# One normalisation batch for each chunk, two frames of the first chunk normalised by ScalarE, and a new order of instructions

### What does this kernel compute?

```python
x = x + dynamic_conv(gn(x), W_weight)          # 5 taps over time, causal, inside a clip of 8 frames
x = x + conv3x3(quantise(gn(x)), weight) + bias
# dynamic_conv: logits = W_weight (4 heads x 5 taps) . channels, softmax over the 5 taps,
#               out[t] = sum over k of weight[k] * in[t - 4 + k], one weight for each head, pixel and frame
# quantise:     clip(round(v / step), -n, n - 1) * step, with a step and n for each group of 16 channels
```

### What was edited?

The first step gets one batch for each chunk, eight in place of five. The statistics of chunk 7 and its moments are issued after the convolution has begun. Frames 2 and 3 of chunk 0 are normalised by ScalarE, frames 0 and 1 by VectorE as before. The programs of TensorE, ScalarE, GpSimd and VectorE are put in a new order throughout, and the counts in the waits follow from it. The diff, cut to the constants, the part ahead of the convolution, and chunk 7's batch (the convolution's own order is left out; its total of 288 matmuls stays):

```diff
-BATCHES = [[(0,), (1,), (2, 3), (4, 5), (6, 7)],
+BATCHES = [[(0,), (1,), (2,), (3,), (4,), (5,), (6,), (7,)],
            [(0,), (1,), (2,), (3,), (4,), (5,), (6,), (7,)]]
 
 
-ROWS_BEFORE_MOMENTS = [[0, 0, 0, 1, 2], [2, 4, 5, 5, 6, 7, 8, 8]]
-MOMENTS_BEFORE_MOMENTS = [[(0, 0), (1, 0), (2, 0), (3, 0), (4, 0)], [(5, 0), (5, 1), (5, 2), (5, 3), (5, 4), (5, 5), (5, 6), (5, 7)]]
-
-MOMENTS_BEFORE_TURN = [(3, 0), (4, 0), (5, 1), (5, 1), (5, 2), (5, 4), (5, 5), (5, 6)]
-
-NORMALISED_BY_VECTOR = [(0, 0), (0, 1), (0, 2), (0, 3)]
+ROWS_BEFORE_MOMENTS = [[0, 0, 0, 0, 1, 1, 2, 6], [2, 4, 5, 5, 7, 7, 8, 8]]
+MOMENTS_BEFORE_MOMENTS = [[(0, 0), (1, 0), (2, 0), (3, 0), (4, 0), (5, 0), (6, 0), (7, 4)], [(7, 0), (7, 1), (7, 2), (7, 3), (8, 4), (8, 5), (8, 6), (8, 7)]]
+
+MOMENTS_BEFORE_TURN = [(4, 0), (6, 0), (7, 1), (7, 1), (7, 2), (7, 4), (8, 4), (8, 6)]
+
+NORMALISED_BY_VECTOR = [(0, 0), (0, 1)]
...
 pe.wait_ge(warm_ready, 1)
-keep_warm(8, first_bank)
+keep_warm(4, first_bank)
 tap_weight_transpose()
+keep_warm(5, first_bank)
+moments(0, 0)
+keep_warm(6, first_bank)
+moments(0, 1)
 keep_warm(1, first_bank)
-moments(0, 0)
+small_transposes()
+keep_warm(1, first_bank)
+token_logits(0, 0, 4)
+moments(0, 2)
+keep_warm(2, first_bank)
+weight_transposes(0)
+keep_warm(1, first_bank)
+weight_transposes(1)
+weight_transposes(2)
 keep_warm(3, first_bank)
-small_transposes()
-keep_warm(2, first_bank)
-moments(0, 1)
-keep_warm(3, first_bank)
-token_logits(0, 0, 2)
+moments(0, 3)
 keep_warm(1, first_bank)
-token_logits(0, 2, 4)
-keep_warm(4, first_bank)
-moments(0, 2)
-weight_transposes(0)
-keep_warm(3, first_bank)
-weight_transposes(1)
-keep_warm(2, first_bank)
 token_logits(1, 0, 1)
 keep_warm(1, first_bank)
 token_logits(1, 1, 2)
+keep_warm(2, first_bank)
+token_logits(1, 2, 4)
 turn_probabilities(0)
-token_logits(1, 2, 4)
-keep_warm(2, first_bank)
-weight_transposes(2)
-keep_warm(2, first_bank)
-moments(0, 3)
-keep_warm(1, first_bank)
+keep_warm(3, first_bank)
+moments(0, 4)
 spread_tap(0, 0)
 spread_tap(0, 1)
 keep_warm(3, conv_ps[1][:])
-spread_tap(0, 2)
 count_fitting()
 keep_warm(2, conv_ps[1][:])
-token_logits(2, 0, 1)
+moments(0, 5)
+token_logits(2, 0, 4)
+keep_warm(2, conv_ps[1][:])
+spread_tap(0, 2)
+keep_warm(3, conv_ps[1][:])
 turn_probabilities(1)
-token_logits(2, 1, 2)
 spread_tap(0, 3)
+moments(0, 6)
+spread_tap(1, 0)
+spread_tap(1, 1)
 keep_warm(1, conv_ps[1][:])
-token_logits(2, 2, 3)
-keep_warm(1, conv_ps[1][:])
-token_logits(2, 3, 4)
-keep_warm(2, conv_ps[1][:])
-spread_tap(1, 0)
-moments(0, 4)
-keep_warm(1, conv_ps[1][:])
-spread_tap(1, 1)
+token_logits(3, 0, 4)
+moments(1, 0)
+keep_warm(5, conv_ps[1][:])
+turn_probabilities(2)
+spread_tap(1, 2)
 pe.wait_ge(general_ready, 1)
 is_general = pe.value_load(general[:], min_val=0, max_val=1)
-keep_warm(1, conv_ps[1][:])
-moments(1, 0)
-keep_warm(4, conv_ps[1][:])
-spread_tap(1, 2)
-token_logits(3, 0, 1)
-turn_probabilities(2)
-token_logits(3, 1, 2)
 spread_tap(1, 3)
-token_logits(3, 2, 4)
 keep_warm(1, conv_ps[1][:])
 spread_tap(2, 0)
+keep_warm(1, conv_ps[1][:])
 spread_tap(2, 1)
-keep_warm(1, conv_ps[1][:])
-convolve(8)
+convolve(6)
...
+spread_tap(5, 0)
+moments(0, 7)
+convolve(1)
...
 squared_means(0, 1)
 squared_means(0, 2)
+normalise(0, 2, 4)
 exponentials(0)
+squared_means(0, 3)
 high_weights(0)
+normalise(1, 0, 1)
 high_parts(0)
-normalise(1, 0, 4)
+normalise(1, 1, 2)
 high_weights(1)
-squared_means(0, 3)
+normalise(1, 2, 4)
+high_weights(2)
+normalise(2, 0, 1)
+squared_means(0, 4)
 take_rows(0)
-high_weights(2)
+exponentials(1)
+normalise(2, 1, 2)
+squared_means(0, 5)
+own_tap(0, 0, 2)
+high_parts(1)
+normalise(2, 2, 3)
+own_tap(0, 2, 4)
+normalise(2, 3, 4)
+normalise(3, 0, 1)
+squared_means(0, 6)
+normalise(3, 1, 2)
+exponentials(2)
+take_rows(1)
+normalise(3, 2, 3)
+high_parts(2)
+normalise(3, 3, 4)
+own_tap(1, 0, 3)
+squared_means(1, 0)
 mean_and_bias(0)
-exponentials(1)
-normalise(2, 0, 1)
-own_tap(0, 0, 3)
-high_parts(1)
-own_tap(0, 3, 4)
-normalise(2, 1, 3)
-take_rows(1)
-normalise(2, 3, 4)
-normalise(3, 0, 2)
-squared_means(0, 4)
-normalise(3, 2, 4)
-own_tap(1, 0, 1)
-exponentials(2)
-own_tap(1, 1, 2)
-normalise(4, 0, 1)
-squared_means(1, 0)
-own_tap(1, 2, 3)
-normalise(4, 1, 2)
-high_parts(2)
+normalise(4, 0, 2)
 own_tap(1, 3, 4)
-normalise(4, 2, 3)
 take_rows(2)
+exponentials(3)
 scaled(0, 0, 2)
 quantise(0, 0)
...
 inverse_deviation(0, 0)
 shift(0, 0)
+inverse_deviation(0, 1)
+step_power()
+shift(0, 1)
+limit_power()
 fixed_zeros()
-step_power()
-limit_power()
-inverse_deviation(0, 1)
-shift(0, 1)
-selection()
 inverse_deviation(0, 2)
 shift(0, 2)
+selection()
 inverse_deviation(0, 3)
+inverse_deviation(0, 4)
+shift(0, 3)
+shift(0, 4)
 add_tap(0, 0)
 add_tap(0, 2)
 add_tap(0, 3)
-shift(0, 3)
+inverse_deviation(0, 5)
+shift(0, 5)
...
 add_tap(2, 3)
 inverse_deviation(1, 1)
+inverse_deviation(0, 6)
 scale(1)
 shift(1, 1)
...
+inverse_deviation(0, 7)
+shift(0, 7)
...
+averaging_matrix()
 warm_zeros()
-averaging_matrix()
 statistics(0, 0, 0)
 statistics(0, 0, 1)
 squared_means(0, 0)
-tap_weights()
 expanded_rows()
 statistics(0, 1, 0)
 negative_mean(0, 0)
 negative_square(0, 0)
+tap_weights()
 deviation_squares(0, 0)
 variance(0, 0)
 statistics(0, 1, 1)
 statistics(0, 2, 0)
 statistics(0, 2, 1)
+normalise(0, 0, 1)
 negative_mean(0, 1)
-normalise(0, 0, 2)
+normalise(0, 1, 2)
+negative_square(0, 1)
+statistics(0, 3, 0)
+deviation_squares(0, 1)
 small_columns()
-negative_square(0, 1)
-normalise(0, 2, 3)
-deviation_squares(0, 1)
-normalise(0, 3, 4)
-statistics(0, 3, 0)
+deviation(0)
+variance(0, 1)
 statistics(0, 3, 1)
 taps_maximum(0)
-variance(0, 1)
+negative_mean(0, 2)
 shifted_logits(0)
+negative_square(0, 2)
 statistics(0, 4, 0)
 taps_sum(0)
-negative_mean(0, 2)
+deviation_squares(0, 2)
 sum_reciprocal(0)
-negative_square(0, 2)
-deviation(0)
+variance(0, 2)
 probabilities(0)
-deviation_squares(0, 2)
 statistics(0, 4, 1)
+negative_mean(0, 3)
 low_parts(0)
+negative_square(0, 3)
 low_weights(0)
-variance(0, 2)
+deviation_squares(0, 3)
 statistics(0, 5, 0)
-statistics(0, 5, 1)
+low_weights(1)
+variance(0, 3)
 quantisation_constants()
 taps_maximum(1)
-low_weights(1)
+low_weights(2)
 shifted_logits(1)
-low_weights(2)
-negative_mean(0, 3)
-deviation(1)
+statistics(0, 5, 1)
+negative_mean(0, 4)
 taps_sum(1)
-negative_square(0, 3)
+negative_square(0, 4)
 sum_reciprocal(1)
-deviation_squares(0, 3)
+deviation_squares(0, 4)
+probabilities(1)
+variance(0, 4)
+statistics(0, 6, 0)
+low_parts(1)
+negative_mean(0, 5)
 product(0, 0)
-probabilities(1)
-variance(0, 3)
-statistics(0, 6, 0)
-general_flag()
-low_parts(1)
+negative_square(0, 5)
 product(0, 1)
 statistics(0, 6, 1)
+taps_maximum(2)
+deviation_squares(0, 5)
+shifted_logits(2)
+variance(0, 5)
 product(0, 2)
-statistics(0, 7, 0)
-statistics(0, 7, 1)
-taps_maximum(2)
+taps_sum(2)
+deviation(1)
+sum_reciprocal(2)
 product(0, 3)
-shifted_logits(2)
+probabilities(2)
+negative_mean(0, 6)
+negative_square(0, 6)
+low_parts(2)
+general_flag()
+statistics(1, 0, 0)
+deviation_squares(0, 6)
+statistics(1, 0, 1)
+variance(0, 6)
 product(1, 0)
-negative_mean(0, 4)
-statistics(1, 0, 0)
-negative_square(0, 4)
-statistics(1, 0, 1)
-deviation_squares(0, 4)
-taps_sum(2)
-variance(0, 4)
-sum_reciprocal(2)
-probabilities(2)
+deviation(2)
 negative_mean(1, 0)
 negative_square(1, 0)
 deviation_squares(1, 0)
 variance(1, 0)
...
+statistics(0, 7, 0)
...
+statistics(0, 7, 1)
...
+negative_mean(0, 7)
+taps_sum(6)
+sum_reciprocal(6)
+negative_square(0, 7)
+product(5, 1)
+deviation_squares(0, 7)
+probabilities(6)
 product(5, 2)
+low_parts(6)
```

More of the change, by code:

```diff
@@ L461, in _ @@
             spread_tap(2, 1)
-            keep_warm(1, conv_ps[1][:])
-            convolve(8)
+            convolve(6)
             spread_tap(2, 2)
-            convolve(4)
-            token_logits(4, 0, 2)
+            convolve(1)
+            token_logits(4, 0, 1)
             turn_probabilities(3)
-            token_logits(4, 2, 3)
             convolve(1)
+            token_logits(4, 1, 3)
+            convolve(1)
+            token_logits(4, 3, 4)
+            convolve(2)
             spread_tap(2, 3)
-            token_logits(4, 3, 4)
@@ L472, in _ @@
-            convolve(1)
+            moments(1, 1)
             spread_tap(3, 0)
-            convolve(1)
-            moments(1, 1)
             convolve(2)
             spread_tap(3, 1)
-            convolve(7)
+            convolve(14)
             spread_tap(3, 2)
-            convolve(6)
[L481 to L494, removed]
-            convolve(3)
[L496 to L538, removed]
+            token_logits(5, 0, 1)
+            turn_probabilities(4)
+            token_logits(5, 1, 2)
@@ new lines, in _ @@
+            convolve(3)
+            token_logits(5, 2, 3)
+            spread_tap(3, 3)
+            moments(1, 2)
+            convolve(1)
+            token_logits(5, 3, 4)
+            convolve(1)
+            spread_tap(4, 0)
+            convolve(4)
+            spread_tap(4, 1)
+            convolve(11)
```

(312 more changed lines are left out.)

### What does the profiler show before the change?

How to read it: one execution, slowest core, us unless ns; L and a number is a source line. 1 busy time by engine, 2 the same in 40 slices (tenths; PEclk the granted TensorE clock), 3 DMA queues, 4 the chain that set the end, 5 groups by cost and what they waited for, 6 DMA issues and landing times.

```text
span 100.7 us, 1925 instructions
## 1 busy us (share of the span) xinstructions
PE 92.9 (92%) x600; PEld 82.8 (82%) x603; DVE 79.6 (79%) x228; ACT 59.0 (59%) x153; POOL 62.8 (62%) x81
## 2 busy tenths in 40 slices
PE   5997998998599999999999999999999999999960
PEld 1345776484298999999999999999999999999950
DVE  1489999999988999999779986899879899322220
ACT  0400297798969879978690899353627638182000
POOL 5217665297098978899789799779977870410000
PEclk9999999999999999999999999999999999999999
DMA  2999940000000000202220022002010412220122
GB/s 31 301 332 377 336 138 3 7 0 0 0 0 3 3 7 0 80 0 86 80 80 0 7 80 80 3 0 85 31 50 0 137 32 80 83 83 24 59 80 80
DMA packets 8785, 7.19 MB, mean 71 GB/s; under 512 B 431, under 2 KB 8644, under 8 KB 8772
## 3 DMA queue, kind: packets, MB, share of 16 engines
q1 hardware_dynamic: 8592, 6.91, 21.7%
q10 hardware_dynamic: 180, 0.11, 0.4%
HBM read 3.81 MB, written 3.21 MB: 70 GB/s over the span
## 4 chain that ended last, share of the span: by engine, by line
PE 67%; DVE 18%; DMA 5%; POOL 3%; ACT 2%; issue 1%; SPq 0%; DVEq 0%; POOLq 0%
PE conv_ps L358 50%; PE tap_ps L348 9%; DVE st L998 6%; PE front_ps L317 5%; DMA x_sb<-in_x_dram 5%; POOL x_sb L868 3%; PE turn_ps L330 2%; DVE w_lo L1146 2%; DVE g_sb L1046 1%; ACT u_int L616 1%; PE turn_ps L299 1%; DVE rc L1068 1%; DVE x_sb L1096 1%; DVE front_ps L1073 1%; DVE parts L1080 1%
## 5 line engine op out<-in xcount | busy, mean ns | idle before, releaser
L358 PE MATMUL conv_ps<-q,w_hi 128*128 128x364 f32 (+1 forms) x144 | 48.7, 338 | 0.2 <-ACT q L626 0.2
L358 PE MATMUL conv_ps<-q,w_lo 128*128 128x364 f32 (+1 forms) x144 | 48.5, 337 | 0.0
L868 POOL TENSOR_TENSOR x_sb<-x_sb,prod 128x784 f32<-128x784 f32 (+3 forms) x26 | 38.6, 1486 | 6.5 <-DVE prod L1096 4.4
L358 PEld LDWEIGHTS conv_ps<-q,w_hi 128*128 128x128 f32 x144 | 27.3, 189 | 0.2 <-ACT q L626 0.2
L358 PEld LDWEIGHTS conv_ps<-q,w_lo 128*128 128x128 f32 x144 | 27.3, 189 | 0.0
L820 POOL TENSOR_TENSOR rstd<-ve,neg_half 128x4 f32<-128x4 f32 (+1 forms) x13 | 15.1, 1161 | 16.2 <-DVE ve L1034 16.2
L1096 DVE TENSOR_TENSOR prod<-g_sb,tap_ps 128x784 f32<-128x784 f32 (+3 forms) x28 | 22.0, 786 | 0.5 <-ACT tap_ps L635 0.2
L616 ACT ACTIVATE u_int<-x_sb,sh,scl 128x196 int32<-128x196 f32 x32 | 16.2, 557 | 7.3 <-POOL sh L837 7.3
L998 DVE BATCH_NORM_STATS2 st<-x_sb 128x6 f32<-128x392 f32 x32 | 17.4, 566 | 2.1 <-DMA x_sb<-in_x_dram 1.9
L1117 DVE SCALAR_TENSOR_TENSOR x_sb<-conv_ps,bias_mean,x_sb 128x196 f32<-128x196 f32 x32 | 11.8, 409 | 8.3 <-PE conv_ps L358 8.3
L348 PE MATMUL tap_ps<-rows,sel 128*128 128x392 f32 (+1 forms) x64 | 17.7, 355 | 0.3 <-issue 0.3
(11 more groups left out here) (72 smaller groups left out, 77.9 us busy)
## 6 DMA issues: line engine op xcount, KB each, us to landing
x_sb<-in_x_dram SPq DMA_DIRECT2D x8, 392.0 KB, 6.7
out_dram<-x_sb SPq DMA_DIRECT2D x15, 196.0 KB, 2.5
wc_raw<-in_L_conv_weight_dram SPq DMA_DIRECT2D x1, 576.0 KB, 6.8
out_dram<-x_sb SPq DMA_DIRECT2D x1, 98.0 KB, 1.9
out_dram<-x_sb ACTq DMA_DIRECT2D x1, 98.0 KB, 2.1
wd_raw<-in_L_conv_W_weight_dram ACTq DMA_DIRECT2D x1, 10.0 KB
delta_row<-in_L_conv_delta_dram ACTq DMA_DIRECT2D x1, 0.0 KB
coded_row<-in_L_conv_coded_dram ACTq DMA_DIRECT2D x1, 0.0 KB
```

The lines of the kernel that those rows point to most:

```text
L358: return pe.matmul(o, weights[:, dy * KS + dx, :], q[:, pair, r0 + dy - 1:r1 + dy - 1, c0 + 2 * (dx - 1):c1 + 2 * (dx - 1)], **flags)
L868: pool.tensor_tensor(xs, xs, product_buffer(c, j)[:, f * PX:CW], ALU.add).then_inc(added, 1)
```

### How long did it take before?

| | |
|---|---|
| three runs, us | 102.02, 106.86, 109.68 (median 106.86) |
| profiled execution, us | 102.44 |
| its span, us | 100.7 |
| TensorE matmuls busy, us (share) | 92.9 (92%) |
| VectorE busy | 79.6 (79%) |
| GpSimd busy | 62.8 (62%) |
| ScalarE busy | 59.0 (59%) |
| TensorE share of the chain that ended last | 67% |

### What did the forecast say?

VectorE's crowded program was taken to set the convolution's start, and that the end. Starting 0.7 us earlier, less 0.1 us for chunk 7's moments, nets about 0.6 of 102.4 us: 101.8 us, range 100.2 to 106.5 us.

### Faster or slower?

Run time went up by 2.3%.

The change made the kernel slower: ratio of the times after to the times before 1.0229, 95% interval 1.0190 to 1.0267, so whether by more than 2% stays open.

The account below looks back on a forecast made before the run.

Parts of the forecast that it names:

- The end moves with the start of the convolution: TensorE from 30.78 to 97.3 us: hardly pauses, so the convolution's start sets the end; forecast start about 30.1 us.
- The first product to x1 comes about 0.3 us earlier: VectorE ahead of the convolution: about 0.6 us of normalisation leaves, some 0.4 us of small steps comes.
- The small steps of one and a half more batches cost some 0.4 us: VectorE ahead of the first product: six added instructions of about 0.15 us overlap to some 0.4 us.
- ScalarE is idle then: Ahead of the first product: two normalisations of 0.37 us, about 0.6 us as pipelined, go from VectorE to idle ScalarE.
- Chunk 7's late statistics and the wait that is filled with a product: Between products and second step's statistics: 0.1 us saved by late statistics, perhaps 0.3 us by a product replacing softmax.
- The strongest way to the other side: Behind the convolution's start: chunk 7's statistics and power delay second chunk's shifts; about 105 us; slower by over 2%: 0.16.
- chunk 7's moments behind the convolution's start: TensorE behind the convolution's start: chunk 7's late moments put 0.1 us back.

### Why was the prediction wrong?

The main cause of the outcome is two placements that came with the new order, not the batches. Five unread matmuls stood ahead of the first moments in TensorE's queue, and the convolution began 0.83 us later (31.61 against 30.78 us). Chunk 6's second-step moments and variance stood behind spread taps and a product of chunk 7, and TensorE lost 1.19 us ahead of chunk 6's convolution. With the zeros written first, four of the five unread matmuls put ahead of the transpose again, and chunk 6's moments and variance moved forward, the changed kernel took 102.6 to 103.4 us, median 102.77, instead of 104.2 to 105.1, median 104.53. The kernel before took 102.0 to 102.4 us beside the changed kernel, and 103.35 us, in one run, beside the repaired one, where the changed kernel was not timed again.

The late chain of chunk 6 lost time twice. Measured against TensorE's last matmul of chunk 5, GpSimd's power began 1.05 us later than in the kernel with only these moments put forward. Its scale and shift then ran beside VectorE's additions and took 0.77 and 0.93 us, instead of 0.20 us each: 1.30 us more, by itself more than the 1.19 us lost. Whether moving VectorE's additions alone would have closed the wait was not tried.

- *The end moves with the start of the convolution, since TensorE hardly pauses behind it.* This held for the kernel before and was carried over to the new order without counting the chains behind it. There the step failed: with chunk 6's moments put forward alone, the time from the first to the last convolution matmul fell from 68.08 to 66.92 us (66.55 before), and the runs from a median of 104.53 to 103.47 us. In the kernel before, chunk 6's pixels were ready only 0.2 us before TensorE wanted them, as its trace shows.
- *The first product to x1 comes about 0.3 us earlier, since VectorE loses 0.6 us of normalisation and gains 0.4 us of small steps.* It came 1.06 us later (21.30 against 20.24 us), 0.67 us of which stood at the first variance already (7.63 against 6.96 us). The sum counted VectorE's instructions and left out what it waits for. The first mean waited 0.99 us for the moments, because TensorE worked off five unread matmuls of 2.09 us in all first. With four of them put behind the moments the first variance came at 6.63 instead of 7.97 us and the convolution began at 30.86 instead of 31.98 us (both with chunk 6's moments early); the late zeros and five unread matmuls ahead of the moments, put into the kernel before, moved its first variance from 6.96 to 7.61 us.
- *The small steps of one and a half more batches cost some 0.4 us.* They cost more. With both placements put right and all four frames of the first chunk on VectorE as before, it took 13.83 us from first variance to first product, against 13.24 us before, with no wait of 0.15 us or more in either. Counted from start to next start, the batches' small steps took 1.55 us (19 of them) instead of 0.96 us (13), so the six added ones took 0.59 us; statistics and softmax took 0.33 us more, and two small steps that had moved behind the product took off 0.27 us.
- *ScalarE is idle then, so two normalisations leave VectorE for 0.6 us.* Whether this gains anything is not settled. Their instructions took 0.54 us less of VectorE, but in the kernel with four unread matmuls put behind the first moments it then waited 0.40 us for the first logits, and the stretch was 13.83 us again. There those unread matmuls delayed the logits themselves (9.17 us, against 8.72 us with all four frames on VectorE and the unread matmuls ahead of the transpose), so the wait is not shown to come from ScalarE. With both placements put right the median was 102.77 us with ScalarE's half and 103.20 us without it, with ranges that overlap.
- *Chunk 7's late statistics and the wait that is filled with a product save about 0.4 us more.* From the first product to the first convolution matmul it took 10.40 us with four unread matmuls put behind the first moments (20.46 to 30.86), against 10.58 us before (20.20 to 30.78): at most 0.2 us of it is seen. So in the two kernels with a repaired start whose rows can be read, the front gains nothing: the convolution began at 30.84 and 30.86 us, against 30.78.
- *The strongest way to the other side: chunk 7's late statistics and power delay the second chunk's shifts.* The kind was right (a late shift that TensorE waits for between chunks), the place was wrong. No wait shows at the second chunk; it was chunk 6, and the wait vanished with chunk 7's first-step statistics left where they were.
- Of the 2.36 us by which the last convolution matmuls ended later (99.69 against 97.33 us), 0.34 us lie in neither cause; chunk 7's moments behind the convolution's start, 0.13 us, are part of it, the rest stays open. The predicted 101.8 us was 2.7 us under the median measured, and the direction was wrong. That the range, up to 106.5 us, holds the measured times is luck: its upper part was meant for the scatter of the repeats and for waits at the second chunk, not for these two causes.

### What carries over to other kernels?

When a change moves filler work, look at what stands behind it in the same in-order queue: five unread matmuls ahead of one small matmul delayed the whole front by 0.65 us or more. When a diff reorders everything, compare for each chunk the time at which its input is ready with the time at which the saturated engine wants it; where a chain had 0.2 us to spare, any step that slips becomes a stall. And look at what the neighbouring engine does at that moment: two multiplications of 0.20 us each on GpSimd took 1.70 us together in a chain that had slipped beside VectorE's additions.

### What did the runs show of the hardware?

GpSimd's two tiny multiplications of 128x4 elements took 0.77 us (from 83.15 us) and 0.93 us (from 84.00 us) in the changed kernel, while VectorE ran additions with both inputs in SBUF:

```profile
82.89 0.97 DVE L1108 TENSOR_TENSOR prod<-prod,prod 128x784 f32<-128x784 f32 x1
83.90 0.97 DVE L1112 TENSOR_TENSOR x_sb<-x_sb,prod 128x784 f32<-128x784 f32 x1
```

They took 0.20 us each (from 82.51 and 82.79 us) with chunk 6's moments put forward, when VectorE ran a product with one input in PSUM:

```profile
82.39 0.97 DVE L1099 TENSOR_TENSOR prod<-g_sb,tap_ps 128x784 f32<-128x784 f32 x1
```

In the kernel before, the shift of the same chunk took 0.84 us (from 81.78 us) beside the first of these additions (81.58 to 82.55 us), so the 0.2 us that were left there are what remained after one such meeting. The Trainium skill, "GPSIMD Engine Reference", section 1 (Specifications), states that GpSimd's SBUF interfaces are shared with VectorE, with contention when VectorE's instruction has two SBUF inputs; the trace agrees, 0.20 against 0.77 and 0.93 us.

Unread 128x512 matmuls early in the execution ran at half the later pace. In the kernel before, eight took 3.60 us from 1.26 us on, about 0.43 us from start to start; three took 0.81 us from 5.69 us on, about 0.22 us from start to start, after TensorE had been busy without a break. The changed start puts its five into the slow stretch (2.09 us), so they cost about twice what they would have cost later. The Trainium skill, "TensorE: Matmul & The Clock Gate", Part 1, gives 426.7 ns from start to start at 512 columns for the lower clock (1.2 GHz) and 215.7 ns for the higher (2.4 GHz); the rows agree with both, although the profile's granted clock is at its top digit throughout.
